# Swapping the first two block products of a slice in a routed gated MLP

## The diff under test

Within a slice, the second product (the one into `pair_ps`) is issued ahead of the first (into `up_ps`), each with its own waits. No operation is added or taken away, and the other engines' programs are as before.

```diff
                     pe.wait_ge(wa_ok, s + 1)
+                    pe.wait_ge(gate1_ok, r)
+                    x_there(X_B21)
+                    blocks(pair_ps, j, W_A12, X_B21, True).then_inc(prod2_ok, 1)
                     pe.wait_ge(silu_ok, s)
                     x_there(X_B11)
                     blocks(up_ps, j, W_A11, X_B11, True).then_inc(prod1_ok, 1)
-                    pe.wait_ge(gate1_ok, r)
-                    x_there(X_B21)
-                    blocks(pair_ps, j, W_A12, X_B21, True).then_inc(prod2_ok, 1)
                     if j == 0 and prev is None:
                         pe.wait_ge(hid_f_ok, s)
                     pe.wait_ge(gate2_ok, r)
```

## What the kernel has to compute

```python
expert = jnp.argmax(cond_8, axis=-1)                       # one expert for each batch
up     = einsum('bsd,bhd->bsh', x, W_up[expert])   + b_up
gate   = einsum('bsd,bhd->bsh', x, W_gate[expert]) + b_gate
hidden = silu(up) * gate
x      = x + einsum('bsh,bdh->bsd', hidden, W_down[expert]) + b_down
h      = einsum('btc,erc->bter', x, As)
x      = x + (x @ W_base.T + b_base) + einsum('bter,eor,be->bto', h, Bs, cond_8) * 2.0
```

## Where the time went without the edit

| What | Value |
|---|---|
| median of 3 runs (lowest, highest) | 2812.62 us (2812.4, 2818.99) |
| profiled execution, time and span | 2812.19 us, 2810.4 us |
| TensorE matmul busy | 2618.3 us, 93% of the span |
| VectorE busy | 1808.4 us, 64% |
| ScalarE busy | 1371.4 us, 49% |
| GpSimd busy | 313.7 us, 11% |
| TensorE's share of the chain that ended last | 89% |
| granted TensorE clock, mean | 0.998 |

### Its profile

How to read it: one execution, slowest core, us unless ns; L and a number is a source line. 1 busy time by engine, 2 the same in 40 slices (tenths; PEclk the granted TensorE clock), 3 DMA queues, 4 the chain that set the end, 5 groups by cost and what they waited for, 6 DMA issues and landing times.

```text
span 2810.4 us, 49772 instructions
## 1 busy us (share of the span) xinstructions
PE 2618.3 (93%) x16172; PEld 2346.2 (83%) x16172; DVE 1808.4 (64%) x2597; ACT 1371.4 (49%) x2355; POOL 313.7 (11%) x388
## 2 busy tenths in 40 slices
PE   6999999999999999999999999999999999999998
PEld 5788888888888888888888888888888888999898
DVE  5676676766677666666666666666666664555555
ACT  3554454544455544554445555545554553433443
POOL 3333333333331000000000000000000000000000
PEclk9999999999999999999999999999999999999999
DMA  6656666666664444443444444444333443333454
GB/s 225 207 194 211 205 226 202 215 211 204 222 211 161 144 131 141 131 136 128 134 132 144 128 132 134 141 135 136 130 130 130 141 140 106 121 123 124 137 172 139
DMA packets 219661, 443.65 MB, mean 158 GB/s; under 512 B 60752, under 2 KB 60880, under 8 KB 219472
## 3 DMA queue, kind: packets, MB, share of 16 engines
q1 hardware_dynamic: 201024, 375.51, 41.0%
q0 software_dynamic: 18432, 67.12, 6.9%
q10 hardware_dynamic: 144, 0.28, 0.0%
HBM read 375.70 MB, written 67.11 MB: 158 GB/s over the span
## 4 chain that ended last, share of the span: by engine, by line
PE 89%; ACT 5%; issue 2%; DVE 2%; DMA 1%; SPq 0%; DVEq 0%; ACTq 0%
PE up_ps L457 10%; PE y_ps L457 8%; PE y_ps L458 8%; PE y_ps L459 8%; PE up_ps L459 8%; PE up_ps L458 8%; PE o_ps L457 6%; PE o_ps L458 6%; PE o_ps L459 6%; PE gate_ps L457 5%; PE gate_ps L459 5%; PE gate_ps L458 5%; ACT silu L745 3%; PE pair_ps L458 2%; PE pair_ps L457 2%
## 5 line engine op out<-in xcount | busy, mean ns | idle before, releaser
L457 PE MATMUL up_ps<-x_hi,w_hi 128*128 128x256 f32 (+2 forms) x1952 | 575.3, 295 | 166.5 <-ACT silu L745 138.5
L892 DVE TENSOR_TENSOR w_lo<-w_raw,w_hi 128x1792 fp32r<-128x1792 f32 (+1 forms) x281 | 517.4, 1841 | 176.6 <-ACT w_hi L635 173.9
L459 PE MATMUL up_ps<-x_hi,w_lo 128*128 128x256 f32 (+2 forms) x1952 | 561.2, 287 | 0.0
L458 PE MATMUL up_ps<-x_lo,w_hi 128*128 128x256 f32 (+2 forms) x1952 | 560.2, 287 | 0.0
L457 PEld LDWEIGHTS up_ps<-x_hi,w_hi 128*128 128x128 f32 x1952 | 368.4, 189 | 219.8 <-issue 188.8
L737 ACT ACTIVATE silu<-up,w_bias 128x256 f32<-128x256 f32 x208 | 106.3, 511 | 706.6 <-DVE up L1016 706.6
L635 ACT ACTIVATE w_hi<-w_raw 128x1792 fp32r<-128x1792 f32 (+1 forms) x281 | 429.0, 1527 | 32.6 <-DMA w_bias<-we_dram 31.9
L457 PE MATMUL y_ps<-hid_hi,d_hi 128*128 128x512 f32 (+2 forms) x1120 | 421.2, 376 | 1.1 <-DVE hid_lo L892 1.1
L459 PE MATMUL y_ps<-hid_hi,d_lo 128*128 128x512 f32 (+2 forms) x1120 | 419.8, 375 | 0.0
L458 PE MATMUL y_ps<-hid_lo,d_hi 128*128 128x512 f32 (+2 forms) x1120 | 419.7, 375 | 0.0
L458 PEld LDWEIGHTS up_ps<-x_lo,w_hi 128*128 128x128 f32 x1952 | 368.0, 189 | 11.4
(11 more groups left out here) (129 smaller groups left out, 4552.3 us busy)
## 6 DMA issues: line engine op xcount, KB each, us to landing
w_raw<-we_dram SPq DMA_DIRECT2D x433, 256.0 KB, 2.8
w_raw<-sums SPq DMA_DIRECT2D x208, 512.0 KB, 3.6
w_raw<-we_dram SPq DMA_DIRECT2D x208, 384.0 KB, 4.4
x_raw<-xt_dram SPq DMA_DIRECT2D x132, 256.5 KB
made<-we_dram POOLq DMA_DIRECT2D x64, 512.0 KB, 4.4
sums<-made POOLq DMA_DIRECT2D x64, 512.0 KB, 3.9
out<-late SPq DMA_DIRECT2D x128, 256.0 KB, 4.5
w_bias<-we_dram SPq DMA_DIRECT2D x283, 3.0 KB, 4.4
```

What stands on the lines that cost most here:

```text
L457: nc.tensor.matmul(ps, left_hi, right_hi, start=start, stop=False, skip_group_check=more)
L458: nc.tensor.matmul(ps, left_hi, right_lo, start=False, stop=False, skip_group_check=more)
L459: return nc.tensor.matmul(ps, left_lo, right_hi, start=False, stop=stop, skip_group_check=more)
L892: nc.vector.tensor_tensor(out, raw, hi, ALU.subtract).then_inc(done, 1)
```

## Timing with the edit

The kernel now needs 2.3% less time.

| | before | after |
|---|---|---|
| median | 2813.02 us (4 runs, 2812.4 to 2818.99) | 2748.41 us (4 runs, 2747.21 to 2749.13) |
| ratio, 95% interval | | 0.9765, 0.9748 to 0.9782 |
| profiled execution, time and span | 2812.19 us, 2810.4 us | 2749.13 us, 2747.3 us |
| granted TensorE clock, mean | 0.998 | 0.998 |

The account below looks back on a forecast made before the run. The prediction took TensorE to bound the kernel: 4 x 0.55 + 3 x 0.1 + 0.2 = 2.7 us a tile, 70 us for 26 tiles, taken as 62 us. Forecast 2751 us, within 2722 to 2786 us.

Parts of the forecast that it names:

- the prediction's first step: First product of a slice: its 0.67 us wait for silu (138.5 us in all) is filled by the 0.72 us pair block.
- The second chain into the same bank: In each slice: needs `one`, so starts 1.6 us after the first product against 2.2; at most about 0.55 us is left.
- slices j = 1, 2 and 5: Down product follows at once and needs hid_lo, which hangs on `one`; these three slices keep about 0.1 us each.
- a tile's first slice, j = 0: Third and fourth products wait for splits of token sums; about 0.2 us is left there.
- the 0.55 + 0.2: Gains forecast for two slices: 0.55 us kept at j = 7, about 0.2 us at j = 0.
- The slices j = 3, 4 and 6: With j = 7: second-layer products ahead of the down product cover its waits, so 0.55 us a slice is kept.
- the first product cannot start earlier: First product of a slice: silu's release does not move; the gain is that the pair block no longer stands behind it.
- The discount: Whole kernel: some of the 70 us is lost on waits not seen, so 62 us was taken.
- The rival: ScalarE's and VectorE's chain from silu to next silu sets every slice's length: about 2810 us; chance 0.05 within 0.3%.

## Looking back

### Why the prediction held, and where a step of it missed

**The main cause.** TensorE waited 0.67 us in 207 of 208 slices until ScalarE's silu had read the bank that the next slice's first product writes: 138.5 us before, 0.3 us after. The product into another bank now runs in that time. That was the prediction's first step, and it held. The Trainium skill's page "Perfetto Trace Analysis", section "Matmuls" under "Optimizing Tensor Performance", says that independent groups should rotate through PSUM banks so that one's evacuation overlaps the next one's matmuls; by this rule the time falls, and the traces agree, with the wait for silu down from 138.5 to 0.3 us.

**Why 64.6 us and not 138.5.** The prediction gave three places where the gain is taken back.

- The second chain into the same bank has to wait for ScalarE's sum `one`. Forecast: it starts 1.6 us after the first product instead of 2.2. Measured: 1.54 to 1.60 us in all slices but j = 0 (medians). Held.
- In slices j = 1, 2 and 5 the down product follows at once and waits for the split hidden values, whose chain hangs on `one`: forecast 0.1 us kept, measured 0.09 to 0.12 us. Held: that wait rose from 1.1 to 25.2 us. Runs show it: with the swap in these three slices alone the kernel gains 8.2 us; with it in j = 3, 4, 6 and 7 alone it takes 2752.22 us, nearly the whole gain; and with the split of the hidden values put ahead of `one` in the three slices the wait falls to 0.9 us and the kernel to 2719.36 us.
- At a tile's first slice, j = 0, the prediction named the splits of the token sums as what the later products wait for, and kept 0.2 us a tile. That wait is there (the third product starts 1.01 us after the first, where 0.81 is usual), but as a whole this step missed. It overlooked that the moved product's own operand is split late: at each tile's start it waited for that split (14.9 us in 26 waits) and held up the first product, which used to wait for silu alone. With the swap left out at j = 0 the kernel took 2747.85 us, against 2748.41 with it, so the swap there brings nothing that the runs can tell; their traces differ by 0.12 us a tile in its favour. Counted from one first product to the next, the delay falls on j = 7, which lasts 12.23 us against 12.22 before the change, while j = 0 is 0.53 us shorter: 0.52 us for the two, against the 0.55 + 0.2 that the prediction gave them.

**What made up for it.** The slices j = 3, 4 and 6 kept 0.63 to 0.65 us where 0.55 was forecast. The prediction's sentence that the first product cannot start earlier was not quite true: silu's release does not move, but TensorE starts 0.05 us behind its end instead of 0.14 us (medians). So a tile came to 2.74 us against 2.7 forecast, from two errors that cancel: that the sum fits so closely is luck.

**The discount.** From its sum of 70 us the prediction took off 8 for waits not seen. Such waits do not show in the slices, which gave 69.1 us in the traces; the whole kernel gained 64.6 us. The profiled execution of the changed kernel is 6 us longer outside the slices, 4.8 us of it ahead of the first product of the first of them, which starts at 98.38 us against 93.60 before. In the kernel that also splits the hidden values ahead of `one`, where TensorE's program is the same up to there, it starts at 94.29 us, so the swap by itself does not explain that delay. What it is stays open, and that the discount fits is luck as well.

**The rival.** The prediction's way to no gain was that ScalarE's and VectorE's chain from silu over `one` and the splits sets the length of every slice. It takes back most of the gain in three slices in eight and not in the others: those with 2.8 to 3.5 us of second-layer matmuls between the second chain and the down product hide it.

### What to carry to other kernels

When an engine waits for a bank to be read, put work for another bank in that place, and then look for the next user of each result in program order: the saved time is kept only where independent work stands between, and here it was worth 0.64 us in a slice with such work and 0.1 us in one without. An operand that is made just in time for the old place can be late for the new one: check each wait that moves along with the work, the first turn of a loop on its own. Where a chain on other engines takes the gain back, the order on those engines is the next thing to change (29.0 us here).

### What the runs showed of the hardware

A wait on TensorE that is shorter than a matmul's modelled duration leaves no idle time in the profile: it shows as longer matmuls. Here TensorE's busy time rose by 31.0 us in an execution that is 63.1 us shorter, and the wait for `one` has to be read from the distance of starts (0.20 us where 0.12 is usual, and 0.22 us behind it).

In these traces the first matmul behind the wait for silu starts sooner when TensorE was at work until then: 0.05 us after silu's end in the record, against 0.14 us behind 0.66 us of idle time (medians over the slices but j = 0). No run tells why.
